# Routing a mixture of experts two chunks at a time, in groups of 2, 4 and 2 chunks, inside a one-core vision tower

## The chip, the cores and the metric

The kernel runs on one core of a Trainium2 chip, as one launch. The metric is the device time of the launch in microseconds (us), the median of several executions. The profile is one further execution, recorded by the hardware profiler. Its span goes from the first to the last instruction; its own time is a little longer.

The engines are TensorE (PE), VectorE (DVE), ScalarE (ACT), GpSimd (POOL) and SyncE (SP). Each works through its own instructions in order and waits on semaphores.

## The reference

The input is four images of 128 x 512. Patches of 8 x 8 give 1024 tokens of 64 numbers per image, 4096 in all.

```python
h = patches @ W.T + b + pos_embed                       # 4 x 1024 x 64
h = h + attn(layernorm(h))    # 8 heads of 8, each token sees 31 neighbours at distance 2
x = layernorm(h)
probs = softmax(x @ gate_w + gate_b)                    # 16 experts
top_probs, top_idx = top_k(probs, 2)                    # weights normalised to sum 1
hidden = silu(x @ w1[e]) * (x @ w2[e])                  # 128 wide, per expert
h = h + sum over the two experts of weight * (hidden @ w3[e])
```

The kernel computes only the two experts that each token picked.

## The kernel before

**Chunks and steps.** The tokens are cut into 8 chunks of 512 (half an image, the even or the odd frames), each of 4 tiles of 128 tokens. Chunk c is embedded in step c, gets queries, keys and values in step c+1 (`qkv`), its attention in step c+2 (`attend`), its projection, second layernorm, logits and top two in step c+3 (`finish`), and what is left of routing in step c+4 (`route`). So one step works on five chunks.

**The order of work** is written out by hand. A step has 64 slots, and each engine goes through the slots and issues what its table names for the slot: `PE_AT`, `ACT_AT`, `DVE_AT`, `POOL_AT` and `SP_AT` (lines 21 to 39), one dict for steps below `PAGES_STEP` and one from there on. A slot isn't a time; it only sets the order in each engine's queue, and semaphores do the rest.

**Attention of a chunk.** Per tile: scores (`score`, L589) into one of two PSUM banks, row maximum and subtraction on DVE (`centre`, L956 and L960), exp on ACT for two tiles at a time (L799), transposes of the probabilities (`turn_probs`, L604), copies (L827), products with V (`apply_probs`, L617). `divide` (L967, L970) divides by the sums. In the next step follow `turn_attn`, `project` (L639), `add_attention` (L977), `stats2` (L933 to L941), `normalise2` on POOL (L453 to L461), `split_x2` on DVE (L989, L991: a rounded part and the rest), `turn_x2`, `make_logits`, `pick_top`.

**Keys.** `spread_keys` (L336) has SP copy the keys of each head to a diagonal layout, 8 DMAs per chunk. The next scores wait for them.

**Routing.** Each token's row is written to a page of 128 rows that belong to one expert. `place_top` (L1012 to L1025) finds the indices of the top two and makes one-hot rows; `rank` (L671, L673) counts on TensorE how many earlier tokens took the same expert; `find_slots` (L1045 to L1086, 19 DVE instructions) turns this into a row number, with the room left in each expert's open page carried from chunk to chunk. This is done once per chunk. `scatter` (L479) writes a chunk's rows by 8 indirect DMAs from POOL. A group of four chunks shares one set of 48 pages (32 full ones and up to 15 partly filled, rounded up to fours), so there are 2 groups.

**Experts.** Pages are worked on in fours, called quads, 12 per group: load (L346), transposes (`turn_pages`, L688), up products with the high and low parts of w1 and w2 (`up`, L710, L711), silu (L854), product of the halves (L1108), transposes (`turn_hidden`, L718), down products (`down`, L725), copy out of bank `b_y` (`copy_y`, L1113), store (L353). `turn_hidden` and `down` share the bank `b_y`, so `turn_hidden` of a quad waits for `copy_y` of the quad before. Where the quads start, and how many slots apart, stands in `QUADS_FROM`.

**Combining.** `gather` (L489) fetches the results of a chunk by 8 indirect DMAs from POOL, at places from `GATHERS_FROM`, once the quads that can hold rows of the chunk are stored. `combine` on DVE (L1120 to L1128) weighs and adds them to the residual, `store` (L358) writes the chunk.

**Weights and zeroes.** ACT rounds w1 and w2 to a high part in step 1 (L903), POOL makes the low part in step 2 (`split_low`, L446), then clears the buffer `w12` (L449), from which ACT writes zeroes to the pages (`zero_pages`, L843).

**Warming products.** `fill` issues plain bf16 products (L522) with no use for their result: 4 ahead of the first patches' transposes and 17 ahead of the first embedding.

## Time and profile before

| what | before |
|---|---|
| median of 3 executions | 331.88 us (329.66 to 332.97) |
| the profiled execution: own time | 329.98 us |
| the profiled execution: span | 328.2 us |
| busy: PE, DVE, ACT, POOL | 228.5, 174.8, 136.5, 180.3 us |
| mean granted TensorE clock | 0.82 of full |
| read from HBM, written | 12.42 MB, 14.68 MB |

Busy time counts neither waits nor the issuing of plain DMAs. An indirect DMA of POOL counts as busy while POOL prepares it. In a row of a timeline the first number is the start in us from the start of the span, the second the duration; "[3.37 <-DVE slots L1078]" says that the engine stood idle for 3.37 us before and what ended the wait. "x4" means that a row merges four instructions. In a row of windows stand the stretch, its length, the busy time of PE, PE's weight loads, DVE, ACT and POOL, then the granted TensorE clock, the DMA engines' share and GB/s. A clock of 1.00 is TensorE's full 2.4 GHz, 0.50 is 1.2 GHz.

### The profile page before, as it was taken

The numbers are of one execution on the slowest core, as the hardware profiler recorded it, in microseconds if no ns is written. First come the engines' busy times: TensorE is split into PE (matmuls) and PEld (weight loads), VectorE is DVE, ScalarE is ACT, GpSimd is POOL, SyncE is SP. The second block draws the span as 40 slices with busy tenths as digits, with TensorE's granted clock in tenths as the row PEclk, the third lists the DMA queues.
The fourth block names the chain that finished last, engine by engine and source line by source line (L and its number), as shares of the span: only waits on it lengthen the run. The fifth ranks groups of instructions, "written<-read, shape, count | busy, mean of one in ns | idle before, by whom it ended". The sixth has DMA issues, their size and how long they took to land.

```text
span 328.2 us, 8542 instructions
## 1 busy us (share of the span) xinstructions
PE 228.5 (70%) x3218; PEld 152.0 (46%) x3218; DVE 174.8 (53%) x655; ACT 136.5 (42%) x222; POOL 180.3 (55%) x211
## 2 busy tenths in 40 slices
PE   1935969778589598596599989758978888860000
PEld 0313343534436336235357647647867777740000
DVE  6410818487496793893874795848221534252101
ACT  1504663707317237045268457542633444520000
POOL 7020795207627557267166236284777777777760
PEclk9985897959859789589599999995595999995555
DMA  6692209420311671301411512332254266533120
GB/s 68 113 184 49 16 20 281 142 18 26 67 8 35 158 310 45 40 26 42 122 51 30 146 54 74 99 94 76 81 154 112 60 172 174 120 74 73 27 44 16
DMA packets 75885, 28.71 MB, mean 87 GB/s; under 512 B 55813, under 2 KB 72774, under 8 KB 75334
## 3 DMA queue, kind: packets, MB, share of 16 engines
q1 hardware_dynamic: 71092, 15.56, 25.1%
q0 software_dynamic: 4096, 6.30, 6.9%
q10 hardware_dynamic: 658, 6.31, 4.6%
q8 instruction: 27, 0.44, 0.6%
q14 instruction: 12, 0.10, 0.1%
HBM read 12.42 MB, written 14.68 MB: 83 GB/s over the span
## 4 chain that ended last, share of the span: by engine, by line
PE 35%; DVE 27%; issue 11%; POOL 9%; ACT 8%; DMA 5%; SPq 2%; POOLq 0%; DVEq 0%; ACTq 0%
PE b_p L589 6%; PE b_h L710 4%; POOL taken L489 4%; PE b_y L718 4%; PE b_m L617 4%; DVE probs L960 3%; ACT silu L854 3%; PE b_h L711 3%; DVE smax L956 3%; PE b_s L522 2%; PE b_y L725 2%; POOL pages_x L479 2%; DVE page_out L1113 2%; PE b_s L568 2%; DVE stats L933 2%
## 5 line engine op out<-in xcount | busy, mean ns | idle before, releaser
L479 POOL DMA_INDIRECT pages_x<-xn_parts,slots x64 | 63.2, 988 | 33.0 <-issue 17.0
L489 POOL DMA_INDIRECT taken<-pages_y,slots x64 | 61.1, 955 | 19.8 <-issue 18.3
L453 POOL TENSOR_TENSOR rstd<-var,neg_half 128x4 f32<-128x4 f32 x16 | 16.6, 1034 | 81.8 <-DVE var L941 81.7
L589 PE MATMUL b_p<-k_diag,qT 128*32 128x496 f32 x256 | 42.4, 763 | 4.6 <-DVE probs L960 3.1
L1108 DVE TENSOR_TENSOR hidden<-silu,b_h 128x512 f32<-128x512 f32 x24 | 16.5, 687 | 41.6 <-ACT silu L854 41.5
L710 PE MATMUL b_h<-w_hi,pageT 128*128 x96 | 30.7, 345 | 2.7 <-ACT pageT L848 1.5
L725 PE MATMUL b_y<-w3s,hiddenT 128*128 x192 | 26.9, 287 | 1.5 <-ACT hiddenT L859 1.5
L711 PE MATMUL b_h<-w_lo,pageT 128*128 x96 | 27.6, 308 | 0.0
L725 PEld LDWEIGHTS b_y<-w3s,hiddenT 128*128 128x128 f32 x192 | 25.7, 208 | 2.8 <-issue 2.8
L710 PEld LDWEIGHTS b_h<-w_hi,pageT 128*128 128x128 f32 x96 | 20.6, 215 | 9.6 <-issue 9.3
L956 DVE TENSOR_REDUCE smax<-b_p 128x8 f32<-128x496 f32 x32 | 21.4, 669 | 3.4 <-PE b_p L589 3.0
L854 ACT ACTIVATE silu<-b_h 128x512 f32<-128x512 f32 x24 | 14.3, 598 | 20.5 <-PE b_h L711 20.5
L848 ACT CAST pageT<-b_t 128x512 fp32r<-128x512 f32 x24 | 14.1, 586 | 21.1 <-PE b_t L688 21.1
L718 PE MATMUL b_y<-ident,hidden 128*128 128x128 f32 x96 | 17.4, 309 | 7.6 <-DVE page_out L1113 6.8
L960 DVE TENSOR_TENSOR probs<-b_p,smax 128x496 f32<-128x496 f32 x32 | 21.6, 675 | 1.6
L827 ACT COPY probsT<-b_p 128x512 f32<-128x512 f32 x32 | 17.8, 582 | 10.4 <-PE b_p L604 5.8
L604 PE MATMUL b_p<-ident,probs 128*128 128x128 f32 x128 | 20.4, 282 | 0.9 <-ACT probsT L827 0.5
L711 PEld LDWEIGHTS b_h<-w_lo,pageT 128*128 128x128 f32 x96 | 20.9, 218 | 0.0
L799 ACT ACTIVATE probs<-probs 128x992 f32<-128x992 f32 x16 | 16.6, 1037 | 9.0 <-DVE probs L960 9.0
L859 ACT COPY hiddenT<-b_y 128x512 f32<-128x512 f32 x24 | 14.1, 587 | 13.4 <-PE b_y L718 13.0
L604 PEld LDWEIGHTS b_p<-ident,probs 128*128 128x128 f32 x128 | 14.1, 141 | 10.4 <-DVE probs L960 7.3
L688 PE MATMUL b_t<-ident,page_in 128*128 128x128 f32 x96 | 17.2, 308 | 1.1 <-DMA page_in<-pages_x 1.1
(131 smaller groups left out, 411.6 us busy)
## 6 DMA issues: line engine op xcount, KB each, us to landing
page_in<-pages_x SPq DMA_DIRECT2D x24, 256.0 KB, 3.3
pages_x<-w ACTq DMA_DIRECT2D x2, 2048.0 KB, 8.0
pages_y<-page_out SPq DMA_DIRECT2D x24, 128.0 KB, 2.3
w<-in_L_ffn_w_dram SPq DMA_DIRECT2D x4, 512.0 KB, 9.0
pages_x<-w ACTq DMA_DIRECT2D x2, 1024.0 KB, 9.8
patches<-in_x_dram SPq DMA_DIRECT2D x32, 32.0 KB, 2.6
k_diag<-kT SPq DMA_DIRECT2D x64, 16.0 KB
pages_x<-xn_parts,slots POOLq DMA_INDIRECT x64, 2.4
```

The lines of the kernel that those rows point to most:

```text
L479: pool.indirect_dma_start(out=pages_x[group_of(c)], out_offset=bass.IndirectOffsetOnAxis(ap=slots[:, c, m:m + 1], axis=0), in_=xn2_parts[: ...
L489: pool.indirect_dma_start(out=taken[:, c % 3, t, k], out_offset=None, in_=pages_y[group_of(c)][0:QUAD * PAGE * quads_of(c)], in_offset=bas ...
L589: ins = pe.matmul(dst[32 * g:32 * g + 32, :], qT[:, q0:q0 + 32], k_diag[:, :, q0:q0 + SPAN], start=True, stop=True)
L604: ins = pe.transpose(b_p[t % 2][:, 128 * k:128 * k + 128], probs[:, t, 2 * k:2 * k + 2].rearrange("p h k -> p (h k)"), ident[:])
L710: pe.matmul(dst, xT, w_hi[:, e].rearrange("p a h -> p (a h)"), start=True, stop=False)
L711: ins = pe.matmul(dst, xT, w_lo[:, e].rearrange("p a h -> p (a h)"), start=False, stop=True)
L718: ins = pe.transpose(b_y[:, PAGE * j:PAGE * j + PAGE], hidden[:, n % 2, j], ident[:])
L725: ins = pe.matmul(b_y[:, E * j:E * j + E], hiddenT[:, n % 2, PAGE * j:PAGE * j + PAGE], w3s[:, e].rearrange("p a o -> p (a o)"), start=Tru ...
L827: nc.scalar.copy(probsT[:, t % 2].rearrange("p k q -> p (k q)"), b_p[t % 2][:]).then_inc(p_copied, 1)
L854: nc.scalar.activation(silu[:, n % 2], h[:, :, 0], ACT.Silu).then_inc(silu_done, 1)
L956: nc.vector.tensor_reduce(smax[:, t], src, AX_X, ALU.max).then_inc(maxed, 1)
L960: nc.vector.tensor_tensor(probs[:, t, :, 0:SPAN], src, smax[:, t].unsqueeze(2).to_broadcast([128, H, SPAN]), ALU.subtract).then_inc(centre ...
```

## The change

- **Batches.** `BATCHES` groups the chunks as (0,1), (2,3), (4,5), (6), (7). `place_top`'s one-hot part, `rank`, `find_slots`, `weigh_top` and `exp_top` run once per batch, in the step that finishes its last chunk, over 8 tiles instead of 4 where the batch has two chunks. The indices (MAX_INDEX) are still found per chunk, now in `pick_top`.
- **The running sum over experts** in `find_slots`, so far a masked 17 x 17 product and a reduce, is one `tensor_tensor_scan` of 17 elements. `find_slots` has 16 instructions.
- **Groups** of 2, 4 and 2 chunks: 32, 48 and 32 pages, 28 quads instead of 24.
- **Order.** All tables are new. `PAGES_STEP` is 9 instead of 1. Scatters have a table of their own, `SCATTERS_FROM`. `xn2_parts` has four buffers instead of two.
- **Late down products.** From quad 16 (`TAIL_QUAD`) on, `down` writes to `b_s`, and `turn_hidden` waits only for ACT's copy of its own bank.
- **Warming products** go to `b_h`: 8, 4 and 3 around the first patches, 18, 2, 4, 4, 2 in the stages up to the embedding of chunk 1, 6 ahead of the first scores.
- **Keys of chunk 0**: four of the eight DMAs are issued by ACT.
- **Weights**: the two halves of the high part are rounded at (step, slot) (2, 6) and (3, 2), the low parts follow at (2, 23) and (3, 20), the clearing behind the second.

```diff
-    dict(centre=(1, 5, 10, 26), count_pages=4, page_ids=23, add_attention=28, stats2=30, weigh_top=32, split_x2=33,
+    dict(centre=(7, 25, 29, 38), count_pages=4, page_ids=17, add_attention=31, stats2=34, weigh_top=34, split_x2=43,
...
-GROUPS = ((0, 1, 2, 3), (4, 5, 6, 7))
-QUADS_FROM = ((7, 60, 22), (12, 14, 22))
-GATHERS_FROM = ((11, 47, 8), (16, 7, 1))
-COMBINE_AFTER = 35
-PAGES_STEP = 1
+GROUPS = ((0, 1), (2, 3, 4, 5), (6, 7))
+TAIL_QUAD = 16
+BATCHES = ((0, 1), (2, 3), (4, 5), (6,), (7,))
+QUADS_FROM = ((8, 56, 14), (11, 8, 19), (14, 44, 18))
+SCATTERS_FROM = ((5, 24, 6), (7, 26, 4), (8, 55, 7), (10, 40, 19), (12, 35, 16))
+GATHERS_FROM = ((12, 4, 12), (14, 62, 6), (18, 33, 4))
+COMBINE_AFTER = 18
+PAGES_STEP = 9
+FILL = {
+    0: dict(turn_tok=8, turn_patches=4, embed=3),
+    1: dict(turn_xn1=18, qk=2, v=4, turn_patches=4, embed=2),
+    2: dict(score=6)}
+HI_AT = ((2, 6), (3, 2))
+LOW_AT = ((2, 23), (3, 20))
...
+        def y_bank(n):
+            return b_s if n >= TAIL_QUAD else b_y
...
-                for h in range(H):
+                for h in range(H // 2 if c == 0 else H):
...
             def turn_hidden(n):
-                wait(pe, y_copied, n)
+                wait(pe, hid_copied, n)
+                wait(pe, y_copied, min(n, TAIL_QUAD))
                 pe.wait_ge(hid_done, n + 1)
...
+                if c == 0:
+                    act.wait_ge(k_copied, 1)
+                    for h in range(H // 2, H):
+                        act.dma_start(k_diag[DH * h:DH * h + DH, h, PAD:PAD + T],
+                                      kT[64 + DH * h:64 + DH * h + DH, :]).then_inc(k_spread, 16)
...
-                nc.vector.tensor_tensor(page_sums[:], page_line[:, X:].unsqueeze(1).to_broadcast([128, X + 1, X + 1]),
-                                        earlier[:], ALU.mult).then_inc(routing, 1)
-                nc.vector.tensor_reduce(page_line[:, 0:X + 1], page_sums[:], AX_X, ALU.add).then_inc(routing, 1)
+                nc.vector.tensor_tensor_scan(line, fresh[:], no_pages[:], 0.0 if n == 0 else page_line[:, n - 1, X:X + 1],
+                                             ALU.add, ALU.add).then_inc(routing, 1)
...
-                        if s == dve_at["route"]:
-                            find_slots(finish)
+                        if batch_ending(finish) is not None and s == dve_at["route"]:
+                            find_slots(batch_ending(finish))
```

Where DVE goes from the top two of chunk 0 to the tokens of the next chunk. Before (the slot finding starts at L1045 and goes on for 16 more rows behind the last one shown):

```order
L970 TENSOR_TENSOR attn<-b_m,inv_sum 128x256
L998 TENSOR_TENSOR logits<-b_p,gate_bias 128x64
L1003 MAX top<-logits 128x8 x4
L1007 TENSOR_TENSOR top_diff<-top 128x4
L1012 MAX_INDEX top_at<-top,logits 128x8 x4
L1015 CAST top_idx<-top_at 128x8
L1019 TENSOR_TENSOR hot<-iota_x,top_idx 128x128
L1025 TENSOR_TENSOR both<-hot 128x64
L1045 MEMSET page_line 128x1
L1047 TENSOR_TENSOR over<-b_m,room 128x16
L1049 TENSOR_TENSOR over_steps<-over,page_steps 128x64
```

Now, at the same place:

```order
L1013 TENSOR_TENSOR attn<-b_m,inv_sum 128x256
L1041 TENSOR_TENSOR logits<-b_p,gate_bias 128x64
L1046 MAX top<-logits 128x8 x4
L1050 MAX_INDEX top_at<-top,logits 128x8 x4
L988 TENSOR_TENSOR resid<-b_s,pos 128x256
```

The tokens (`resid<-b_s,pos`) stand directly behind the indices. One-hot rows and slot finding come only in the next step, behind chunk 1's indices, for both chunks.

Where DVE works on the third and fourth tile of a chunk's scores (`smax`, `probs`) and on the residual add of the chunk ahead (`resid<-b_m,resid`). Before:

```order
L956 TENSOR_REDUCE smax<-b_p 128x8
L960 TENSOR_TENSOR probs<-b_p,smax 128x8x62
L956 TENSOR_REDUCE smax<-b_p 128x8
L960 TENSOR_TENSOR probs<-b_p,smax 128x8x62
L977 TENSOR_TENSOR resid<-b_m,resid 128x256
L933 BN_STATS stats<-resid 128x6 x4
L938 BN_AGGR mv<-stats 128x2 x4
L941 TENSOR_SCALAR var<-mv 128x4
L989 CAST xn_parts<-xn 128x4x64
L991 TENSOR_TENSOR xn_parts<-xn,xn_parts 128x4x64
L967 RECIPROCAL inv_sum<-b_m 128x32
```

Now:

```order
L999 TENSOR_REDUCE smax<-b_p 128x8
L1003 TENSOR_TENSOR probs<-b_p,smax 128x8x62
L1020 TENSOR_TENSOR resid<-b_m,resid 128x256
L976 BN_STATS stats<-resid 128x6 x4
L981 BN_AGGR mv<-stats 128x2 x4
L984 TENSOR_SCALAR var<-mv 128x4
L999 TENSOR_REDUCE smax<-b_p 128x8
L1003 TENSOR_TENSOR probs<-b_p,smax 128x8x62
L1032 CAST xn_parts<-xn 128x4x64
L1034 TENSOR_TENSOR xn_parts<-xn,xn_parts 128x4x64
L1010 RECIPROCAL inv_sum<-b_m 128x32
```

The residual add and its statistics moved ahead of the fourth tile's maximum and subtraction.

POOL's last stretch, from the normalisation of the last chunk on (`pages_x` rows are scatters, `taken` rows gathers). Before:

```order
L461 TENSOR_TENSOR xn<-xn,rstd 128x256
L479 DMA pages_x<-xn_parts,slots 6144x128 x12
L489 DMA taken<-pages_y,slots 128x64
L479 DMA pages_x<-xn_parts,slots 6144x128
L489 DMA taken<-pages_y,slots 128x64 x63
```

Now, up to the first two scatters of chunk 7:

```order
L495 TENSOR_TENSOR xn<-xn,rstd 128x256
L514 DMA pages_x<-xn_parts,slots 4096x128 x5
L524 DMA taken<-pages_y,slots 128x64
L514 DMA pages_x<-xn_parts,slots 4096x128
L524 DMA taken<-pages_y,slots 128x64
L514 DMA pages_x<-xn_parts,slots 4096x128
L524 DMA taken<-pages_y,slots 128x64
L514 DMA pages_x<-xn_parts,slots 4096x128
L524 DMA taken<-pages_y,slots 128x64
L514 DMA pages_x<-xn_parts,slots 4096x128 x2
```

In all 16 scatters and 64 gathers stand there now, 13 and 64 before. Four gathers of chunk 0 stand ahead of the first scatter of chunk 7, and the other scatters of chunk 7 alternate with gathers of chunks 0 and 1.

## Rows read from the trace of the kernel before

**Rows 1.** The page: the chain that ended last, by engine.

```profile
PE 35%; DVE 27%; issue 11%; POOL 9%; ACT 8%; DMA 5%; SPq 2%; POOLq 0%; DVEq 0%; ACTq 0%
```

**Rows 2.** Timeline of POOL: first scatter of chunk 7, last gather. Start, duration in us.

```profile
228.03 0.96 POOL L479 DMA_INDIRECT pages_x<-xn_parts,slots  x1 [3.37 <-DVE slots L1078]
...
317.83 0.95 POOL L489 DMA_INDIRECT taken<-pages_y,slots  x1 [0.30 <-issue]
```

**Rows 3.** Timeline of DVE: one cycle, from one attention division to the next.

```profile
86.67 0.36 DVE L967 RECIPROCAL inv_sum<-b_m 128x32 f32<-128x32 f32 x1 [3.02 <-PE b_m L617]
...
88.95 0.20 DVE L1015 CAST top_idx<-top_at 128x8 f32<-128x8 uint32 x1
...
91.00 0.46 DVE L1055 TENSOR_TENSOR page_sums<-page_line,earlier 128x289 f32<-128x289 f32 x1
...
94.30 0.42 DVE L945 TENSOR_TENSOR resid<-b_s,pos 128x256 f32<-128x256 f32 x1
...
101.55 0.41 DVE L977 TENSOR_TENSOR resid<-b_m,resid 128x256 f32<-128x256 f32 x1
...
103.12 0.17 DVE L941 TENSOR_SCALAR var<-mv 128x4 f32<-128x4 f32 x1
...
105.74 0.29 DVE L989 CAST xn_parts<-xn 128x256 fp32r<-128x256 f32 x1 [1.97 <-POOL xn L461]
...
107.96 0.36 DVE L967 RECIPROCAL inv_sum<-b_m 128x32 f32<-128x32 f32 x1 [1.46 <-PE b_m L617]
```

**Rows 4.** Timeline of DVE: the divisions of chunks 5, 6 and 7.

```profile
154.71 0.42 DVE L970 TENSOR_TENSOR attn<-b_m,inv_sum 128x256 f32<-128x256 f32 x1
...
182.77 0.43 DVE L970 TENSOR_TENSOR attn<-b_m,inv_sum 128x256 f32<-128x256 f32 x1
...
204.16 0.42 DVE L970 TENSOR_TENSOR attn<-b_m,inv_sum 128x256 f32<-128x256 f32 x1
```

**Rows 5.** Timelines of PE and DVE at the start: warming products, last memset, first tokens.

```profile
7.28 1.86 PE L522 MATMUL b_s<-ident_bf 128*128 128x512 bf16 x4 [0.39 <-ACT tokWT L780]
...
10.76 6.10 PE L522 MATMUL b_s<-ident_bf 128*128 128x512 bf16 x17 [0.76 <-ACT patchT L785]
...
7.86 3.69 DVE L926 MEMSET k_diag<- 64x4352 f32 x1 [0.95 <-issue]
17.61 0.42 DVE L945 TENSOR_TENSOR resid<-b_s,pos 128x256 f32<-128x256 f32 x1 [6.06 <-PE b_s L544]
```

**Rows 6.** Timelines of POOL and DVE around POOL's clearing of w.

```profile
43.43 4.52 POOL L446 TENSOR_TENSOR w_lo<-w,w_hi 128x2048 fp32r<-128x2048 f32 x1
48.01 3.51 POOL L449 MEMSET w<- 128x4096 f32 x1
...
50.13 1.41 DVE L941 TENSOR_SCALAR var<-mv 128x4 f32<-128x4 f32 x1
```

**Rows 7.** Timeline of DVE: quads 7, 8, 15, 16 copied out; two windows.

```profile
228.88 0.42 DVE L1113 COPY page_out<-b_y 128x256 f32<-128x256 f32 x1
...
234.35 0.42 DVE L1113 COPY page_out<-b_y 128x256 f32<-128x256 f32 x1 [0.28 <-PE b_y L725]
...
265.81 0.42 DVE L1113 COPY page_out<-b_y 128x256 f32<-128x256 f32 x1
...
269.41 0.42 DVE L1113 COPY page_out<-b_y 128x256 f32<-128x256 f32 x1
...
220.00:240.00 20.00, 17.44 (x118) 15.38 (x119) 10.25 (x49) 9.20 (x14) 12.98 (x14) 0.57 0.28 79
...
260.00:280.00 20.00, 17.48 (x136) 15.33 (x136) 8.55 (x18) 9.67 (x17) 14.86 (x17) 1.00 0.61 154
```

**Rows 8.** The page, DMA issues: line, count, KB each, us from issue to landing.

```profile
pages_y<-page_out SPq DMA_DIRECT2D x24, 128.0 KB, 2.3
```

**Rows 9.** Timelines of SP and PE: the keys of chunk 1 and the scores behind them.

```profile
42.21 6.15 SPq L336 DMA_DIRECT2D k_diag<-kT  x8
...
49.86 3.37 PE L589 MATMUL b_p<-k_diag,qT 128*32 128x496 f32 x16 [1.38 <-DMA k_diag<-kT]
```

More of the change, by code:

```diff
@@ L40 @@
-ZERO_AT = ((2, 54), (5, 54))
-QUAD_AT = dict(turn=1, copy=1, up=5, silu=5, gate=13, flip=24, take=24, down=30, hand=36, store=61)
-GROUPS = ((0, 1, 2, 3), (4, 5, 6, 7))
-QUADS_FROM = ((7, 60, 22), (12, 14, 22))
-GATHERS_FROM = ((11, 47, 8), (16, 7, 1))
-COMBINE_AFTER = 35
-LAST_STEP = 18
-PAGES_STEP = 1
-FILL = (
-    dict(turn_patches=4, embed_patches=17),
-    dict(turn_xn1=9, turn_patches=22),
-    dict(score=24),
-    dict(),
-    dict())
+    dict(patches=58, keys=58),
+    dict(patches=13, keys=36))
@@ L97, in gathers_at, with batches_in, scatters, scatters_at @@
     return [(group, c, m) for group, c, m, at in GATHERS if at == SLOTS * step + slot]
+def batches_in(group):
+    return len([b for b in BATCHES if b[0] in group])
+def scatters():
+    out = []
+    for batch, (step, slot, every) in enumerate(SCATTERS_FROM):
+        for m in range(8 * len(BATCHES[batch])):
+            out.append((BATCHES[batch][m // 8], m % 8, SLOTS * step + slot + every * m))
+    return out
+SCATTERS = scatters()
+def scatters_at(step, slot):
+    return [(c, m) for c, m, at in SCATTERS if at == SLOTS * step + slot]
 def combines_at(step, slot, after):
@@ L758, in _ @@
                             make_logits(finish)
-                        if s == pe_at["rank"]:
-                            rank(finish)
+                        if batch_ending(finish) is not None and s == pe_at["rank"]:
+                            rank(batch_ending(finish))
                     if qkv is not None:
@@ L1075, in find_slots @@
+                nc.vector.tensor_tensor(picked[:, :, 0:tiles], hot[:, :, 0:tiles], slot_of[:, 0:tiles].unsqueeze(1).to_broadcast([128, 2, tiles, X]),
                                         ALU.mult).then_inc(routing, 1)
-                dve.wait_ge(routing, done + 11)
-                with nc.allow_low_precision(reason="whole numbers, at most one of a row is not zero"):
-                    nc.vector.tensor_reduce(slots[:, c].rearrange("p (k t) -> p k t", k=2), picked[:], AX_X,
-                                            ALU.add).then_inc(routed, 1)
@@ L1080, in find_slots @@
                 nc.vector.tensor_tensor(moved[:], moved[:], a, ALU.add).then_inc(routing, 1)
                 dve.wait_ge(routing, done + 12)
-                nc.vector.tensor_tensor(fill_at[:, 1], moved[:], total, ALU.add)
-                nc.vector.scalar_tensor_tensor(room[:, 1], page_line[:, X + 1:], float(PAGE), over[:], ALU.mult,
+                with nc.allow_low_precision(reason="whole numbers, at most one of a row is not zero"):
+                    nc.vector.tensor_reduce(slots[:, b, 0:2 * tiles].rearrange("p (k t) -> p k t", k=2), picked[:, :, 0:tiles], AX_X,
+                                            ALU.add).then_inc(routed, 1)
```

352 lines of the change are left out of this document (184 added, 168 removed).

## The prediction

> **What bounds the kernel now.** I read the page first, then the timelines of GpSimd (POOL), VectorE (DVE) and TensorE (PE), then the waits and the windows. On the page no engine is near full and the chain that ended last changes its engine all the time [rows 1]. So the kernel is read in two stages, parted by T, the moment when the slots of the last chunk are known: 227.8 us (the last slots reduce starts at 227.5).
>
> Behind T the POOL queue is the bound. Its first scatter of chunk 7 starts at 228.03, its last gather at 317.83, and between them stand 72 indirect DMAs (8 scatters, 64 gathers): 89.8 us / 71 = 1.26 us each, without a gap worth naming [rows 2]. From the start of the last gather to the end of the span (landing, three DVE instructions, store) it is 328.2 - 317.8 = 10.4 us. TensorE matters there only where it lets POOL wait.
>
> Ahead of T a cycle runs per chunk, 21.3 us from one reciprocal of the attention sums to the next (86.67 to 107.96) [rows 3]. DVE works through nearly all of it up to the residual add and its statistics, then comes a drain (exp, transposed probabilities, products) in which DVE mostly waits. Everything DVE has between the reciprocal and the fourth score maximum lengthens the cycle. The placing of the top two and the slot finding are in there: from 88.95 to 94.30, 5.35 us with the wait for the ranks [rows 3].
>
> **The change part by part**, against the profiled execution (span 328.2, its own time 329.98, 0.6% under the median 331.88).
>
> Ahead of T:
> - Slots for two chunks at once: in the steps that finish chunks 0, 2 and 4 the whole 5.35 us leaves DVE's row, though each still finds its top indices. 3 x 5.35 = -16.0.
> - A slotting itself: the 289-wide multiply and the reduce like it (0.5 us each with the gap) give way to one scan over 17 elements. The trace has no scan; the nearest 16- and 17-wide DVE rows are 0.17 to 0.2, the pair it replaces is 1.0, so 0.2 to 1.0; I take 0.2. For two chunks ten instructions grow by 64 or 128 elements; from 4 elements in 0.17 to 256 in 0.41 [rows 3] that is 0.06 per 64, in all 0.9, and four more small rank products 0.2. Three pairs +0.3 each, two singles -0.6 each: -0.3.
> - The fourth score quarter now stands behind the residual add and its statistics on DVE (second piece of order above). These took from 101.55 to 103.29, 1.7 us, inside the drain [rows 3]; now they lie ahead of it. Both ends: 0 (the drain also held the normalised copy, whose split started at 105.74 and was waited for) and 1.7. Some comes back, as this copy is ready earlier, so I take 1.0. Six steps: +6.0.
> - The first pages: they entered beside chunk 6's attention, whose cycle was 182.8 - 154.7 = 28.1 against 21.4 for the next, which held three groups of four pages (quads) [rows 4]. Now quads begin one step later, with their rows long scattered, so that cycle falls towards the 21.3 of [rows 3]; I leave 1.2 of the gap standing for times at half clock: -5.6. The next one holds a fourth quad, 3.6 at the later rate [rows 7], less TensorE's spare: +3.3.
> - Start: 17 warming products stood between the first patches and their embedding, 6.1 us; DVE waited 6.06 there for the first tokens, its last memset being over at 11.55 [rows 5]. Now three stand there, under ScalarE's copy. Tokens can come at 11.6 instead of 17.6: -6.0. The 18 new products ahead of the first xn1 transpose have some 5 us of cover (the sum, the statistics, three POOL instructions). At the 0.46 us of the first four [rows 5] they take 8.3, at half of that 4.2. Bounds: -6.0 and -2.7; as twelve products run before the patches, I take -6.0.
> - Half of the low weights and the zeroing of w on POOL now come right behind the normalised copy of chunk 0, just as DVE wants to split that copy. Rows: a tiny DVE instruction, else 0.17, took 1.41 us and ended when POOL's memset did, while the BN statistics beside the same memset kept their time [rows 6]. So some DVE instructions stand still during a long POOL one. If the split is such a one it waits up to 4.5 us [rows 6], of which the split has some 2 us in hand. Bounds 0 and 4.5; I take 1.5, between the no-hold and the 2.5 that would be left, less 0.8 for a shorter wait on the keys there [rows 9]: +0.7.
> - First keys: ScalarE issues four of the eight DMAs, about 3 us (SP needs 6.15 for eight [rows 9]), ahead of its copies of V, which wait for products meanwhile: 0, or +1.
> - Page tables, page counts, scatter order: they lie beside the drain or in POOL's idle time. Cover gone, a page count costs its 0.6 us.
>
> The Trainium skill, "SBUF — State Buffer", section "SBUF: two separate sides", says that VectorE and GpSimd take a shared port pair as an exclusive lock for a whole instruction, and names VectorE instructions in a two-port mode, or with two SBUF inputs against a GpSimd one that reads SBUF. It speaks against the change: both instructions of the split would be of these kinds. By the rule the port term would be the upper bound, 4.5; by the undisturbed BN statistics beside the memset alone it would be 0.
>
> Sum ahead of T: -16.0 - 0.3 + 6.0 - 5.6 + 3.3 - 6.0 + 0.7 = -17.9. T moves from 227.8 to 209.9.
>
> Behind T:
> - POOL: three scatters of chunk 6 are still behind T, as gathers of chunk 0 stand among them (third piece of order), so 75 indirect DMAs remain instead of 72: 3 x 1.26 = +3.8. A gather now comes first; quad 7 is copied out just ahead of the last slotting, so its rows lie in memory by T and POOL starts about 1 us earlier: -1.0.
> - Pages: 28 quads instead of 24, as three groups need 32 + 48 + 32 pages; behind T are 20 instead of 16. POOL reaches the first gather of group 1 after 27 DMAs, T + 33.5; it needs the first eight quads of that group stored. At full clock a quad takes 3.6 us, at half clock 5.5 [rows 7], and TensorE was at half clock for most of 220 to 240 (mean 0.57), at full one in 260 to 280 [rows 7]. With quad 8 out at T + 6 and three more at 5.5, the eighth is out at T + 37 and stored 3 us later (2.3 of them the store [rows 8]): POOL would wait 6. All at full clock: T + 34, a wait of 0.5. I take 3. After that 48 gathers take 60 us, and 12 quads 43, so POOL does not wait again.
> - The own bank for late down products: the transposes of the hidden rows no longer wait for DVE's copy (0.42 us a quad [rows 7]) of the quad before. Twelve quads x 0.42 = 5 us off TensorE's row; they lie beside POOL's gathers: 0, and at most the 3 us of the wait above.
>
> Behind T: 3.8 - 1.0 + 3 = +5.8. In all 328.2 - 17.9 + 5.8 = 316.1 us of span, 317.9 us of execution. At the level of the median of before, which is 1.9 us above its profiled run, this is 319.8: I forecast **320**, 3.6% less.
>
> **The rivals.**
> - A, larger gain: the add costs nothing (6 us back) and the split isn't held (1.5). For it: DVE's idle time of 1.97 and 1.46 in the drain shows that two chains end there together, and the add shortens one. Against: the reciprocal still waits for exp and the products. 320 - 6 - 1.5 = 312.5, with a tail at full clock 310.
> - B, the keys take over: without slotting a cycle is 21.3 - 5.35 + 1.0 = 17 us, and the next scores need the keys, whose eight issues take 6 us from the copied keys on; they made TensorE wait 1.38 once [rows 9]. Three zeroing transfers now fall beside them. If each short cycle is held up 2.5 us: 327.5, and this is near the 1%. Against: even then only one wait is on the trace.
> - C, slower: TensorE keeps half clock through the tail. The first late quad at T + 6, nineteen more at 5.5 (104.5), 3 of store, seven gathers (8.8) and 10.4: T + 132.7 = 342.6 of span, 346 at the median's level. For it: row 220 to 240, and more idle gaps around T. Against: from 260 to 280 the same loop ran at full clock. With q us per quad the end is T + 28.2 + 19q: from q = 4.1 TensorE and no longer POOL ends the kernel, from 4.75 it is slower than before.
> - D, no gain worth measuring: the pair of chunks saves its 16 us, but the queue order makes the last POOL work start no earlier, as nine scatters of chunk 5 stand ahead of the last normalisation: 11 us more there, 331. Against: by the rows they end a few us before that normalisation is due.
>
> **How the numbers follow.** My forecast 0.55, A 0.22, B 0.11, C 0.04, D 0.08. About 1% (3.3 us) is what a measurement of this kernel can tell from no change. Faster by over 1%: the forecast, A and most of B, 0.87; within 1%: rest of B and most of D, 0.08; slower: C and a tail of D, 0.05. The range takes in A's 310 and B's 328.
>
> **What would show it.** Right: T near 210; intervals between divisions of 17 to 19 us in the steps that finish chunks 0, 2, 4 and 23 in those between; the first tokens near 11.6; 75 indirect DMAs behind T at 1.26 us with one gap of 0 to 6 before the gathers of chunk 2; a split of chunk 0 that starts late beside w_lo. Wrong: keys named as what the scores wait for in every cycle, gaps in POOL's tail over 10 us, or late quads over 4.1 us apart.

## The result and the profile after

| what | before | after |
|---|---|---|
| median | 331.41 us (329.66 to 332.97, 4 executions) | 325.08 us (319.28 to 327.66, 4 executions) |
| profiled execution: own time, span | 329.98, 328.2 us | 327.66, 325.9 us |
| busy: PE, DVE, ACT, POOL | 228.5, 174.8, 136.5, 180.3 us | 236.1, 164.8, 141.4, 179.1 us |
| mean granted clock | 0.82 | 0.88 |

The ratio of the times is 0.9715 (95% interval 0.9644 to 0.9787): faster, by 2.8% where 3.6% was forecast. The ratio, here and below, compares only the executions within 1.5% of the fastest of their kernel (two of these four), while the medians, which take in all, lie 1.9% apart. The profiled execution of after is 2.6 us above the median of its four. Behind T stands what was forecast; T came too late: 220.5 us instead of 209.9 (the end of the last slots reduce; the table below has its start).

The chain that ended last, on the page of after (as [rows 1]): the keys' transfers and SyncE's issues (SPq) are in it now.

```profile
PE 36%; DVE 25%; ACT 11%; issue 10%; POOL 7%; DMA 5%; SPq 4%; ACTq 1%; POOLq 0%; DVEq 0%
PE b_h L740 5%; PE b_p L628 5%; POOL taken L524 5%; DVE probs L1003 4%; DVE smax L999 3%; PE b_h L741 3%; SPq L372 3%; PE b_s L760 3%; DMA k_diag<-kT 3%; PE b_p L639 2%; ACT silu L900 2%; PE b_h L554 2%; PE b_y L749 2%; PE b_m L651 2%; ACT pageT L894 2%
```

Behind T, timeline of POOL after (as [rows 2]): the first gather of chunk 0 at T, the first gather of chunk 2 with its wait, the last gather.

```profile
220.51 0.98 POOL L524 DMA_INDIRECT taken<-pages_y,slots  x1 [2.66 <-issue]
...
256.15 0.94 POOL L524 DMA_INDIRECT taken<-pages_y,slots  x1 [1.44 <-DMA pages_y<-page_out]
...
315.49 0.94 POOL L524 DMA_INDIRECT taken<-pages_y,slots  x1 [0.30 <-issue]
```

From the first to the last start are 95.0 us for 74 steps; less the gap of 1.4, 1.26 to 1.27 us each, as before. The last gather starts 10.4 us ahead of the end, as before. From T to the end: 105.7 us against 100.7, +5.0; forecast +5.8.

Windows of after (as [rows 7]): TensorE had a clock of 0.93 right behind T (0.57 in the same window before), so the slow quads that were to make the gap 3 us did not come.

```profile
220.00:240.00 20.00, 17.48 (x125) 14.79 (x125) 6.51 (x21) 9.51 (x17) 14.91 (x16) 0.93 0.48 132
```

Ahead of T, each cycle goes from one RECIPROCAL of the attention sums to the next, as in [rows 3]. This table is made from those rows of DVE's timelines (and the slots reduce for T), of all kernels that the text compares; S is a cycle that holds a slot finding in the changed kernel; the last column but one holds two, for chunks 6 and 7. "Forecast" is before plus the terms of the prediction (T is 0.5 lower than in its text, as it starts from 227.5).

| us | to chunk 0 | c1 | c2 | c3 S | c4 | c5 S | c6 | c7 S | to T | T |
|---|---|---|---|---|---|---|---|---|---|---|
| before | 46.3 | 17.6 | 22.8 | 21.3 | 22.8 | 23.4 | 28.1 | 21.4 | 23.8 | 227.5 |
| forecast | 40.3 | 19.3 | 18.5 | 22.6 | 18.5 | 24.7 | 18.2 | 24.1 | 23.2 | 209.4 |
| after | 42.2 | 17.5 | 16.4 | 25.1 | 25.6 | 23.0 | 17.3 | 27.9 | 25.3 | 220.2 |
| a_again | 42.2 | 18.2 | 16.4 | 23.9 | 26.2 | 25.8 | 16.9 | 27.3 | 25.0 | 221.9 |
| e4_single | 42.9 | 17.3 | 21.1 | 24.5 | 24.2 | 21.6 | 21.6 | 26.8 | 25.0 | 225.0 |
| e3_quarter | 42.8 | 19.5 | 16.7 | 24.5 | 24.5 | 23.3 | 19.3 | 27.8 | 25.4 | 223.8 |
| e1_zero | 41.9 | 18.8 | 16.3 | 25.1 | 19.8 | 22.6 | 16.4 | 29.3 | 24.9 | 215.1 |
| e2_port | 41.9 | 15.5 | 16.4 | 24.2 | 24.4 | 24.3 | 18.5 | 28.0 | 25.0 | 218.2 |
| e7_zero_port | 42.4 | 15.4 | 16.5 | 24.5 | 20.7 | 23.9 | 17.0 | 28.1 | 24.9 | 213.3 |
| e8_zero2 | 42.7 | 15.2 | 16.5 | 26.1 | 18.5 | 23.5 | 18.2 | 27.9 | 25.4 | 213.9 |

Two of the three cycles freed of the slotting (c2, c6) are shorter than forecast. The third, c4, is 7 us longer. In it stands this row of TensorE's timeline (as [rows 9]), the chain of waits that leads to it, and ScalarE's issues of the zeroes beside it:

```profile
108.36 3.53 PE L628 MATMUL b_p<-k_diag,qT 128*32 128x496 f32 x16 [6.35 <-DMA k_diag<-kT]
```

```profile
97.68 1.93 SPq L372
99.61 0.04 issue
99.66 0.62 SPq L372
100.28 0.04 issue
100.32 0.79 SPq L372
101.11 0.46 issue
101.57 6.66 DMA k_diag<-kT
108.23 0.14 issue
108.36 3.53 PE b_p L628 x16
```

```profile
99.36 0.33 ACTq L889 DMA_DIRECT2D pages_x<-w  x1
...
99.72 0.72 ACTq L889 DMA_DIRECT2D pages_x<-w  x1
```

One issue of a key transfer took 1.93 us instead of 0.63, and the last one landed 6.66 us after its issue, behind 3 MB of zeroes issued some 2 us before it. The scores waited 6.35 us. On VectorE the wait for them is 5.3 us:

```profile
110.30 0.67 DVE L999 TENSOR_REDUCE smax<-b_p 128x8 f32<-128x496 f32 x1 [5.34 <-PE b_p L628]
```

The wait costs a second time. TensorE's granted clock was 0.50 from 104 to 112, and the 16 score products behind the wait took 3.53 us; in e10_late_quads below, where they hardly waited and the clock was 1.00, they took 1.87.

### The profile page after: what moved, and what is told of

Its sections match the earlier page's. It is cut to its first block, busy times and chain, and to the rows that moved or that the text cites. A ratio compares the mean times of both kernels' runs of the same rounds, so it can differ in the third digit from the quotient of the medians.

```text
span 325.9 us, 8821 instructions
## 1 busy us (share of the span) xinstructions
PE 236.1 (72%) x3343; PEld 159.8 (49%) x3343; DVE 164.8 (51%) x580; ACT 141.4 (43%) x231; POOL 179.1 (55%) x211
## 4 chain that ended last, share of the span: by engine, by line
PE 36%; DVE 25%; ACT 11%; issue 10%; POOL 7%; DMA 5%; SPq 4%; ACTq 1%; POOLq 0%; DVEq 0%
PE b_h L740 5%; PE b_p L628 5%; POOL taken L524 5%; DVE probs L1003 4%; DVE smax L999 3%; PE b_h L741 3%; SPq L372 3%; PE b_s L760 3%; DMA k_diag<-kT 3%; PE b_p L639 2%; ACT silu L900 2%; PE b_h L554 2%; PE b_y L749 2%; PE b_m L651 2%; ACT pageT L894 2%
## 5 line engine op out<-in xcount | busy, mean ns | idle before, releaser
L524 POOL DMA_INDIRECT taken<-pages_y,slots x64 | 61.4, 960 | 23.0 <-issue 21.6
L487 POOL TENSOR_TENSOR rstd<-var,neg_half 128x4 f32<-128x4 f32 x16 | 16.4, 1026 | 87.4 <-DVE var L984 87.4
L628 PE MATMUL b_p<-k_diag,qT 128*32 128x496 f32 x256 | 39.6, 721 | 13.8 <-DMA k_diag<-kT 7.1
L1155 DVE TENSOR_TENSOR hidden<-silu,b_h 128x512 f32<-128x512 f32 x28 | 19.2, 686 | 48.9 <-ACT silu L900 48.9
L740 PE MATMUL b_h<-w_hi,pageT 128*128 x112 | 31.9, 315 | 7.6 <-ACT pageT L894 4.7
L741 PE MATMUL b_h<-w_lo,pageT 128*128 x112 | 29.3, 290 | 0.0
L740 PEld LDWEIGHTS b_h<-w_hi,pageT 128*128 128x128 f32 x112 | 21.4, 192 | 13.4 <-issue 13.1
L900 ACT ACTIVATE silu<-b_h 128x512 f32<-128x512 f32 x28 | 16.7, 598 | 25.7 <-PE b_h L741 25.7
L894 ACT CAST pageT<-b_t 128x512 fp32r<-128x512 f32 x28 | 16.5, 588 | 23.0 <-PE b_t L718 23.0
L999 DVE TENSOR_REDUCE smax<-b_p 128x8 f32<-128x496 f32 x32 | 21.3, 667 | 8.6 <-PE b_p L628 8.4
L839 ACT ACTIVATE probs<-probs 128x992 f32<-128x992 f32 x16 | 16.5, 1028 | 18.4 <-DVE probs L1003 18.4
L1003 DVE TENSOR_TENSOR probs<-b_p,smax 128x496 f32<-128x496 f32 x32 | 21.6, 675 | 1.6
L639 PE MATMUL b_p<-ident,probs 128*128 128x128 f32 x128 | 19.8, 287 | 2.6 <-DVE probs L1003 2.6
L554 PE MATMUL b_h<-ident_bf 128*128 128x512 bf16 x51 | 16.8, 476 | 4.9 <-ACT v_span L860 2.7
L628 PEld LDWEIGHTS b_p<-k_diag,qT 128*32 128x32 f32 x256 | 7.4, 127 | 26.2 <-issue 16.0
L760 PE MATMUL b_y<-w3s,hiddenT 128*128 x128 | 17.6, 283 | 3.5 <-ACT hiddenT L905 3.5
L905 ACT COPY hiddenT<-b_y 128x512 f32<-128x512 f32 x28 | 16.4, 586 | 6.8 <-PE b_y L749 6.7
## 6 DMA issues: line engine op xcount, KB each, us to landing
pages_x<-w ACTq DMA_DIRECT2D x1, 1024.0 KB, 11.2
```

The lines of the kernel that those rows point to most:

```text
L524: pool.indirect_dma_start(out=taken[:, c % 3, t, k], out_offset=None, in_=pages_y[group_of(c)][0:QUAD * PAGE * quads_of(c)], in_offset=bas ...
L554: pe.matmul(b_h[:, 0:512], ident_bf[:], ident_bf[:].unsqueeze(1).to_broadcast([128, 4, 128]), start=True, stop=True)
L628: ins = pe.matmul(dst[32 * g:32 * g + 32, :], qT[:, q0:q0 + 32], k_diag[:, :, q0:q0 + SPAN], start=True, stop=True)
L639: ins = pe.transpose(b_p[t % 2][:, 128 * k:128 * k + 128], probs[:, t, 2 * k:2 * k + 2].rearrange("p h k -> p (h k)"), ident[:])
L740: pe.matmul(dst, xT, w_hi[:, e].rearrange("p a h -> p (a h)"), start=True, stop=False)
L741: ins = pe.matmul(dst, xT, w_lo[:, e].rearrange("p a h -> p (a h)"), start=False, stop=True)
```

## The experiments

All are the changed kernel with one edit unless said otherwise. Medians are of six or twelve executions. The changed kernel's own median over all its ten executions (four above, six in a_again) is 325.75 us, 319.3 to 329.7; differences below are against that. The kernel before has 330.93 over the 56 executions beside them. The changed kernel's ten executions have a standard deviation of 3.2 us, so by my estimate six executions against these ten are uncertain by about 3 us either way. Smaller differences of medians are too small to tell from none; what an edit does to a wait is read from the profiles. The runs come from four chips, on which the kernel before has medians of 330.1 to 331.9.

**a_again, the changed kernel once more.**

> The changed kernel once more, unaltered, on the chip of the next three, since its first four executions lay between 319.3 and 327.7 us. If the profiled execution of 327.7 was only an unlucky one, the same cycles appear again and the clock or the wait for the keys of chunk 4 differs: median 321 to 326; a wait for those keys above 4 us again if the zeroes cause it.

325.92 us (321.6 to 329.7); ratio to before 0.9788 (0.9719 to 0.9857). The wait for the keys of chunk 4 is there again, and c5 took 25.8 instead of 23.0 with the same instructions. A single profile tells a cycle of this stage to 2 or 3 us only.

**e1_zero, the zeroes elsewhere.**

```
-ZERO_AT = ((4, 43), (5, 59), (4, 13))
+ZERO_AT = ((4, 13), (6, 10), (8, 10))
```

> The changed kernel with the zeroing transfers of the pages issued elsewhere in ScalarE's queue (4,13), (6,10), (8,10), none close before a spreading of keys. In the changed kernel TensorE waited 6.35 us for the keys of chunk 4 after the division at 101.6, with 3 MB of zeroes on their way, and the cycle took 25.6 us. Theory (the zeroes hold up the keys): the wait falls to 1.5 to 2.5, that cycle to 20 to 22, T moves from 220.5 to about 216, time -3 to -5 us against the changed kernel. Rival (the eight issues on SP, which start only when the last scores of the chunk before are done, are late by themselves): the wait stays above 4 and the time within 1 us.

The wait is 1.28 us instead of 6.35 and c4 takes 19.8: the zeroes were its cause.

```profile
104.11 3.18 PE L628 MATMUL b_p<-k_diag,qT 128*32 128x496 f32 x16 [1.28 <-DMA k_diag<-kT]
```

T is 5.1 us earlier in the profile. The median is 323.65 (320.0 to 327.7), 2 us less, under the 3 to 5 expected and, by itself, too small to tell from none. The gap before the gathers of chunk 2 was 1.2 us, so nothing is lost there. But TensorE stood still once in c4, in the middle of a run of products:

```profile
116.26 0.88 PE L651 MATMUL b_m<-v_span,probsT 128*32 128x18 f32 x56
119.74 0.26 PE L651 MATMUL b_m<-v_span,probsT 128*32 128x18 f32 x8 [2.60 <-issue]
```

**e2_port, w_lo behind the split.** One line in `split_low`, ahead of the subtraction:

```
+                wait(pool, lo_made, n)
```

> The changed kernel with the second w_lo subtraction on GpSimd held back until VectorE has split the first chunk's normalised rows. Theory (the split stood still beside the subtraction, 4.59 us for an instruction of 0.4): the CAST takes 0.3 to 0.6 us, the logits of chunk 0 come 4 us earlier, of which the cycle 60.2 to 76.5 keeps 1 to 4. Rival (DVE waits for the exponentials and the sums there anyway): the CAST is short again and the time is the same within 1 us.

Timelines of POOL and DVE in the changed kernel around the split of chunk 0, then DVE's here:

```profile
52.76 4.52 POOL L479 TENSOR_TENSOR w_lo<-w,w_hi 128x2048 fp32r<-128x2048 f32 x1
...
52.84 4.59 DVE L1032 CAST xn_parts<-xn 128x256 fp32r<-128x256 f32 x1 [1.12 <-POOL xn L495]
57.47 0.42 DVE L1034 TENSOR_TENSOR xn_parts<-xn,xn_parts 128x256 fp32r<-128x256 f32 x1
```

```profile
52.76 0.29 DVE L1033 CAST xn_parts<-xn 128x256 fp32r<-128x256 f32 x1 [1.11 <-POOL xn L496]
53.09 0.43 DVE L1035 TENSOR_TENSOR xn_parts<-xn,xn_parts 128x256 fp32r<-128x256 f32 x1
```

The hold was 4.3 us and c1 keeps 2.0 of it by these two profiles. The five profiles with w_lo held back have c1 at 15.1 to 15.5, the seven without it (other than e3_quarter, whose edit moves the copy itself) at 17.3 to 18.8. The median is 323.91 us (318.2 to 327.7), 1.8 less, by itself too small to tell from none.

**e3_quarter, the fourth scores back in front.**

```
-    dict(score=(2, 8, 11, 20), turn_attn=9, project=16, ...      # PE_AT
+    dict(score=(2, 8, 11, 15), turn_attn=9, project=16, ...
-    dict(centre=(7, 25, 29, 38), ...                             # DVE_AT
+    dict(centre=(7, 25, 29, 30), ...
```

> The changed kernel with the fourth quarter of the scores back ahead of the residual add on VectorE and ahead of the projection on TensorE, as in the kernel before. My prediction priced the later place at +1.0 us a step over six steps: by it this kernel is 4 to 6 us faster than the changed one. Second theory (the late quarter also delays the keys of the next chunk, which wait for the last scores): the wait for keys falls too, 6 to 10 us faster. Rival (the normalised copy, which this makes later, ends the cycle together with the probabilities): 0, or 2 us slower.

All three were wrong or too small: 329.13 us (325.5 to 333.8, twelve executions), 3.4 us slower, and the ratio to before is 0.9939 (0.9899 to 0.9979). The keys' wait stayed. By the table c1 and c6 grew by 2 us each, c2 by 0.4. In c1 the normalised copy comes 1.0 us later, counted from the reciprocal: its CAST, held by POOL in both kernels, starts at 54.48 instead of 52.84. The products behind it then ran at half clock (1.09 instead of 0.63 us for the first four). In c6, which neither keys nor slots disturb, DVE took 6.96 us from the first maximum to the fourth difference and 6.55 from there to the next reciprocal in the changed kernel, 6.02 and 9.60 here. With the fourth scores in front, TensorE's projection, transposes, queries, keys and values stand behind them, in the drain; and the copy comes 14.3 us after the reciprocal instead of 13.7:

```profile
165.56 0.29 DVE L1032 CAST xn_parts<-xn 128x256 fp32r<-128x256 f32 x1 [2.91 <-POOL xn L495]
165.89 0.43 DVE L1034 TENSOR_TENSOR xn_parts<-xn,xn_parts 128x256 fp32r<-128x256 f32 x1
170.60 0.36 DVE L1010 RECIPROCAL inv_sum<-b_m 128x32 f32<-128x32 f32 x1 [4.29 <-PE b_m L651]
```

But the clock differs too. TensorE had 0.50 from 158 to 161 here and 1.00 at the same point of c6 in the changed kernel. The second pair of scores shows it, there and here:

```profile
157.00 1.04 PE L628 MATMUL b_p<-k_diag,qT 128*32 128x496 f32 x8
```

```profile
157.77 1.79 PE L628 MATMUL b_p<-k_diag,qT 128*32 128x496 f32 x8 [0.25 <-DVE probs L1003]
```

With the projection and the transposes behind them it cost TensorE 1.7 us, and c6 grew by 2. So the time says that the earlier place costs; how much of that is the order itself and how much the clock that came with it stays open.

**e4_single, every chunk slotted alone.**

```
-BATCHES = ((0, 1), (2, 3), (4, 5), (6,), (7,))
+BATCHES = tuple((c,) for c in range(CHUNKS))
```
with `SCATTERS_FROM` split so that each scatter keeps its slot.

> The changed kernel with all chunks slotted singly, everything else (groups, places of scatters, fills, banks) as it is. It costs three slot findings more, 5.1 us each on VectorE, less about 0.9 us that a finding for two costs more. Theory A (VectorE's row sets the cycles, as my prediction had it): +12 to +15 us against the changed kernel, T near 234. Theory B (in the cycles without slotting the keys take over, so that little of the 5.1 was gained): +3 to +8 us, with the waits for keys gone from TensorE's rows.

330.83 us (328.4 to 335.2, twelve executions): the two-chunk slots are worth 5.1 us, not 16. With this one edit the kernel is no faster than the one before (ratio 0.9978, 0.9937 to 1.002). Theory B's size is right; its reason holds for one cycle only. By the table, c2 and c6 gain 4.7 and 4.3 from the slots for two. c4 gains nothing: here the keys are all issued ahead of the zeroes (102.6 against 104.9) and TensorE does not wait for them, and in the changed kernel that wait takes it all. c3, c5 and c7, which keep a finding, are 0.6 to 1.4 longer in the changed kernel's profile, which is within what a single profile can tell.

**e7_zero_port, both edits.**

> The changed kernel with both edits of the first two experiments: zeroes issued elsewhere, and the second w_lo subtraction held back until the split is done. In their profiles the one took 5.8 us off the cycle of chunk 4 and the other 2.0 us off that of chunk 1. Theory (both lie on the path to the last slots): T 7 to 8 us ahead of the changed kernel's, near 213, time -5 to -8 us. Rival (TensorE's quads behind T are waited for once T is early): the gap before the gathers of chunk 2 grows by what T gained, and the time stays within 2 us.

321.61 us (317.4 to 323.7), 4.1 less, clear of the noise but short of the 5 to 8 expected; T 213.3. The gap before the gathers of chunk 2 is 1.85 us: the rival is out. c4 still has its stop, now 3.58 us:

```profile
112.19 0.90 PE L652 MATMUL b_m<-v_span,probsT 128*32 128x18 f32 x56
116.67 0.26 PE L652 MATMUL b_m<-v_span,probsT 128*32 128x18 f32 x8 [3.58 <-issue]
```

**e8_zero2, both edits with the zeroes in the cycles that hold a slot finding** (`ZERO_AT = ((4, 13), (5, 2), (7, 2))`).

> The kernel of the double edit (second w_lo held back) with the 3 MB and the last 2 MB of zeroes issued at the start of the steps whose cycle holds a slot finding, (5,2) and (7,2), where TensorE and ScalarE wait for VectorE anyway. In the double edit the zeroes at (6,10) still held TensorE up once: 3.58 us named issue in the middle of the products with V, while the DMA engines moved 420 GB/s and TensorE's own instruction transfers stood among them. Theory (that gap is the instruction fetch behind the zeroes): it goes, the cycle of chunk 4 falls from 20.7 to 16.5 to 17.5, T from 213.3 to about 210, time -3 to -4 us against the double edit, near 318. Rival (the gap has another cause, or the zeroes hold the patches and the slotting step instead): the cycle of chunk 4 stays at 20 or that of chunk 3 grows by as much; time the same within 1.

The stop is gone, c4 takes 18.5:

```profile
115.00 1.04 PE L652 MATMUL b_m<-v_span,probsT 128*32 128x18 f32 x64
```

But c3, now beside the zeroes, grew by 1.6 and c6 by 1.2, so T is no earlier. In c3 the keys are late in the same way: the last is issued at 74.2, behind the first zeroes at 73.9, and lands 6.8 us later. TensorE asks for them only at 79.5, as that cycle holds the slot finding, and waits 1.60:

```profile
81.14 3.53 PE L629 MATMUL b_p<-k_diag,qT 128*32 128x496 f32 x16 [1.60 <-DMA k_diag<-kT]
```

320.89 us (316.2 to 323.3), ratio to before 0.965 (0.9572 to 0.9729). It has the lowest median measured, 4.9 us under the changed one; from e7_zero_port it can't be told, so the time is the rival's and the 3 to 4 us did not come.

**e5_bank, no own bank** (`TAIL_QUAD = 28`).

> The changed kernel with the down products of all quads in the bank that the transposes of hidden rows use, as in the kernel before. My prediction: the own bank takes 0.42 us off each of 12 late quads, 5 us, beside GpSimd's gathers, so its worth is 0 and at most 3 us. Theory: quads behind T 4.0 to 4.1 us apart instead of 3.65; quad 15 out 3 us later, the gap before the gathers of chunk 2 grows from 1.4 to about 4.5, time +1 to +4. Rival (nothing waits for the quads): +0 to +0.5.

The median is 330.08 us, but its executions lie at 318.4, 319.7 and four at 329.6 to 331.7. Up to T this kernel issues the same instructions as the changed one, and the profile is of an execution of 330.55 us. It has T at 222.6 (a_again 221.9), and behind T 106.3 us against 106.0, with quads 16 to 27 copied out 3.71 us apart on average against 3.67. By the profile the bank is worth 0.3 us, so what made this execution long is not the bank; the medians can't decide more. The theory is out, as quads did not come 4 us apart; the rival's +0 to +0.5 is what the profile shows.

**e6_start, the old numbers of warming products.**

```
-    0: dict(turn_tok=8, turn_patches=4, embed=3),
-    1: dict(turn_xn1=18, qk=2, v=4, turn_patches=4, embed=2),
-    2: dict(score=6)}
+    0: dict(turn_patches=4, embed=17),
+    1: dict(turn_xn1=9, turn_patches=22),
+    2: dict(score=24)}
```

> The changed kernel with the warming products of the kernel before: 4 and 17 ahead of the first embedding, 9 and 22 in the next step, 24 ahead of the first scores. Theory (the 17 stand ahead of the first tokens, 6.06 us of wait before): the first tokens come near 17.6 instead of 12.0, the division of chunk 0 near 46.7 instead of 42.5, time +4 to +6. Rival (the gain is lost before the keys and the first scores): the division of chunk 0 within 1 us.

342.22 us (330.5 to 346.4), far over both. And it is no way back. The 9, 22 and 24 stand in the table of the kernel before, but in rows that `PAGES_STEP = 1` makes it pass over: its trace has 21 warming products, the 4 and the 17 of [rows 5], the changed kernel's 51, this one's 76. So only the 17 undo a part of the change. First tokens at 15.2 instead of 12.0 (17.6 was expected; the 17 took 4.61 us here and 6.10 before), and then the 22 and the 24, which neither kernel has, put the division of chunk 0 at 54.3, 12.1 late:

```profile
9.79 4.61 PE L554 MATMUL b_h<-ident_bf 128*128 128x512 bf16 x17
...
27.08 7.25 PE L554 MATMUL b_h<-ident_bf 128*128 128x512 bf16 x22 [1.81 <-ACT v_span L860]
...
36.03 5.35 PE L554 MATMUL b_h<-ident_bf 128*128 128x512 bf16 x24
```

So warming products at the start stand on the path nearly at their full length. That holds for the changed kernel's own as well: the 6 ahead of the first scores are products that the kernel before does not have.

**e9_warm, e8_zero2 with warming products in the gaps of c3 and c5**: 10 ahead of each of the first two rankings, 6 ahead of the attention transposes, 4 ahead of the page ids, 4 ahead of the third scores.

> The kernel before this one, with idle products added where TensorE waits in the steps with a slot finding: 10 ahead of each of the first two rankings, 6 ahead of the attention transposes, 4 ahead of the page ids and 4 ahead of the third scores behind it. In the changed kernel the granted clock fell to 0.50 in 86-91 and 127-132 after stretches in which TensorE was busy for a fifth or less, and the cycle of chunk 5 took 23.0 in one profile and 25.8 in another. Theory (the half clock makes these cycles 2 to 3 us longer, and activity in the gaps keeps it full): clock 1.00 in them, cycles of chunks 3 and 5 at 21.5 to 22.5 instead of 24 to 25.8, time -4 to -5 us, and a narrower spread. Rival (VectorE's own row sets these cycles): within 1 us, or slower by what the products delay.

323.19 us (319.3 to 324.4), 2.3 over e8_zero2, hardly to be told from none; the 4 to 5 us of gain did not come. In c5 the clock was full until 135 and the cycle took 23.3 against 23.5. In c3 the first scores ran at half clock all the same, and the 14 products behind them stood in the way of the page ids (3.46 us of wait on VectorE), 27.3 against 26.1.

**e10_late_quads, the first quads later** (`QUADS_FROM`: (9, 50, 11) for (8, 56, 14)).

> The changed kernel with the first eight quads issued later, from (9,50) every 11 slots instead of from (8,56) every 14, so that at most two of them lie in the cycle of chunk 7 instead of four. My prediction gave that cycle 24.7; it took 27.9, with 13.8 us from the last centring to the division where other cycles have 6 to 8. Theory (the quads between the probabilities lengthen the drain by 2 us each): that cycle falls to 22 to 25. What stands in doubt is whether it pays: the eight quads must be done anyway before the ninth, so T moves earlier by 0 to 5 and the gap before the gathers of chunk 2 grows by as much; time within 2 us. Rival (the cycle is long for another reason, such as half clock): it stays above 27.

342.20 us (338.8 to 344.4): wrong by 15. c7 fell to 25.0, as expected, but from there to T it took 31.9 instead of 25.3, and POOL waited for the rows of chunk 0:

```profile
236.99 0.98 POOL L524 DMA_INDIRECT taken<-pages_y,slots  x1 [21.55 <-DMA pages_y<-page_out]
```

This kernel also shows the border of the keys' wait. Its zeroes stand at the same slots as in the changed one, but its keys were issued a little earlier (timelines of SP and ACT, then TensorE's scores):

```profile
93.29 6.13 SPq L372 DMA_DIRECT2D k_diag<-kT  x8
...
99.24 0.33 ACTq L889 DMA_DIRECT2D pages_x<-w  x1
...
102.23 1.87 PE L628 MATMUL b_p<-k_diag,qT 128*32 128x496 f32 x16 [0.57 <-DMA k_diag<-kT]
```

The last of eight issues began about 98.8, ahead of the zeroes, and the wait was 0.57. In the changed kernel, a_again, e2_port, e3_quarter, e5_bank and e6_start at least the last key issue came behind the first zeroes, and TensorE's wait in c4 was 4.8 to 6.5 in each.

**e11_best, the version that the runs seemed to point to**: w_lo held back, `ZERO_AT = ((4, 13), (4, 30), (7, 2))`, and scatters of chunk 6 from (10, 2) every 6 slots instead of (10, 40) every 19.

> The version that the runs point to: the second w_lo subtraction held back until the split is done, all zeroes well ahead of a spreading of keys that the next scores need soon ((4,13), (4,30) and (7,2)), and six of the eight scatters of chunk 6 ahead of the last normalisation, where GpSimd waited 9 us for the variance, instead of four of them beside and three behind T. Theory: cycle of chunk 4 at 16.5 to 17.5 (25.6 in the changed kernel, 20.7 and 18.5 in the two double edits), T near 210; 72 indirect DMAs behind T, but GpSimd then reaches the gathers of chunk 2 earlier while quad 15 comes some 33 us after T as before, so of the 3.8 us of the scatters only what is left of the gap is won and the gap grows to 4 to 6; time 317 to 320, 2 to 2.5% under the changed kernel. Rival (the zeroes now hold up the keys of chunk 3, whose issues took 8.2 us beside 4 MB of them): the cycle of chunk 3 grows to 27 or more and the time stays at 321 to 323.

325.56 us (322.9 to 328.5), above both expectations, a loss of 4 to 5 to the two kernels it was built from. The zeroes did what they should: c3 to c6 took 24.5, 18.5, 22.8, 16.6, and chunk 7's division came at 184.1, 10.9 earlier than in the changed kernel. Then T took 31.1 us instead of 25.3. POOL's queue shows it: the last scatters of chunk 5 now stood behind the first of chunk 6, which waits for its slots, and eleven scatters ran ahead of the last normalisation.

```profile
190.52 0.95 POOL L515 DMA_INDIRECT pages_x<-xn_parts,slots  x1 [7.15 <-DVE slots L1128]
...
203.15 0.96 POOL L515 DMA_INDIRECT pages_x<-xn_parts,slots  x1 [0.30 <-issue]
204.12 1.05 POOL L488 TENSOR_TENSOR rstd<-var,neg_half 128x4 f32<-128x4 f32 x1
```

In the changed kernel that last row is this, with 9 us of idle time before it:

```profile
209.22 1.04 POOL L487 TENSOR_TENSOR rstd<-var,neg_half 128x4 f32<-128x4 f32 x1 [9.03 <-DVE var L984]
```

This is rival D of the prediction, made by my own edit.

## Why the prediction was right, and where it was wrong

The time fell inside the range and on the right side, 5 us above the forecast. Behind T the steps held. Ahead of T several missed: T moved by 7.3 us instead of 17.9 in the profile. The two largest misses, 11 and 9 us, were of opposite sign, so that the time came as near as it did is in good part luck.

- **Slots for two, -16.0: the step that failed.** It let 5.35 us leave VectorE's row three times and counted each in full. Undone alone, it is worth 5.1 us (e4_single). In c2 and c6 4.7 and 4.3 us came, in c4 it went into the keys' wait and the half clock behind it. That is rival B's mechanism with twice its price (5.3 us on VectorE, not 2.5), in one cycle instead of three. In c4 the changed kernel is even 1.4 longer than e4_single. That T is 4.8 earlier and not 7.6 lies in c3, c5 and c7, which single profiles do not settle. I had the three transfers of zeroes beside the keys in view, and priced them from a wait of 1.38 [rows 9] that had no zeroes beside it.
- **The fourth score quarter, +6.0: wrong sign.** Undone, it costs 3.4 us (e3_quarter), so the later place is a gain, by the table mostly in c1 and c6 and not 0.6 in each step. I weighed VectorE's row alone. The normalised copy comes earlier, which c1 shows with 1.0 us. TensorE's projection and products now run beside the fourth centring and no longer in the drain; that this pays is argued and not shown, as the clock differed in c6. Rival A had half of this (the add costs nothing). This error of 9 hid most of the one above.
- **Slotting itself, -0.3.** The scan took 0.20 to 0.25 us, as taken.
- **First quads, -5.6, and the fourth quad, +3.3.** c6 came at 17.3 (forecast 18.2). c7 took 27.9 instead of 24.1, with 13.8 us of drain where the cycles before have 6 to 8; with no quad finished in it (e10_late_quads) it still takes 25.0, but with a clock of 0.50 in its last 6 us. What of c7's length is the quads and what the clock stays open.
- **Start, -6.0.** The first tokens came at 12.0, 5.6 earlier, the division of chunk 0 4.1 earlier: the second tokens' embedding came 5.9 earlier (26.2 instead of 32.1), but then six warming products of 2.04 us stand ahead of the first scores, where the kernel before has none. The prediction had no term for them. No wait for the keys stands ahead of these scores in this profile.
- **The port, +1.5 in +0.7.** The CAST stood still for 4.3 of the 4.5 us that [rows 6] gave as the bound; 2.0 reached the path (e2_port; 2.8 between the means of all profiles with and without the hold), where 2.5 was the most I left. I took a middle between two mechanisms where one of them had to be right. The Trainium skill, "SBUF — State Buffer", section "SBUF: two separate sides", has this as an exclusive lock for a whole instruction; the trace agrees: the CAST of 0.29, begun 0.08 us behind POOL's subtraction, took 4.59 and ended 0.15 us behind it.
- **Cycles c3 and c5, unchanged but for +1.3.** c3 took 25.1 for 22.6. Page ends, page counts and top weights now stand among the centrings there, 1.6 us of VectorE's row between 85.1 and 91.1; the prediction put the page counts beside the drain. TensorE had half clock for parts of both cycles (0.54 from 86 to 91); e9_warm, which raised the clock in c5, gained 0.2 there. Why c3 takes 24 us and more in all these kernels, e4_single too, stays open beyond that.
- **Behind T, +5.8: +5.0.** 75 indirect DMAs at 1.26 as forecast; the gap was 1.4, not 3, since quads came 3.7 apart from the start and not 5.5. The own bank: 0.3 by the profile, 0 as forecast.
- Rival C did not come (clock 0.93 in 220 to 240). Rival D did not come in the change.

## What to carry to other kernels

Work taken out of the busiest engine's row pays only as far as the next thing of that cycle is early: before counting it, look for what each shortened cycle waits for, and for large transfers that another queue issues within a few us of the small ones on the path. When instructions swap places on one engine, redo the row of every engine that feeds the same end; here VectorE's row said +6 and the run said -3. Look at the granted clock of both profiles before a difference of a cycle is put down to the order. And before a number is called the old one, count the instructions in the old trace; a table can hold rows that never run. And a transfer that has no due time belongs where the engines wait for something else, ahead of the small urgent ones or long before them, not just in front.

## What the runs showed of the hardware

- Small transfers behind large ones: eight key transfers of 16 KB for chunk 4 that were all issued before 3 MB of zeroes from another engine's queue cost no wait beyond 0.57 us (e10_late_quads, e4_single); with at least the last of them issued after the first zeroes it was 4.8 to 6.5 us (six profiles). In e8_zero2 and e9_warm the keys of chunk 3 landed just as late, 6.7 to 6.8 us after the last issue, and the wait was 1.6 and 2.2, as TensorE asked later; the zeroes themselves landed 9.3 and 11.2 us after their issue in the changed kernel. In c4 a border of about 1 us in the issue decides over 5 us of time. The executions of the changed kernel and of e5_bank spread from 318 to 332 us, those of e7_zero_port and e8_zero2 from 316 to 324. This fits, but only one execution of each was profiled, and e1_zero, without the wait, has 327.7 too.
- TensorE stood still for 2.60 and 3.58 us between the 56th and 57th product of one run, named issue, with zeroes on their way (e1_zero, e7_zero_port), and not at all with the zeroes elsewhere (e8_zero2). In both the transfers of that stretch held one of kind "instruction"; in e8_zero2 they held two, without zeroes beside them and without a stop. The Trainium skill, "Runtime: NRT & Kernel Launch", section "Instruction fetch mechanics", says that each engine's sequencer fetches its next instructions over a DMA queue of its own, in blocks, mostly hidden; that a block came late behind the zeroes fits, and no run isolates it.
- The same instructions gave c5 as 23.0 us in one execution and 25.8 in another; the granted clock of 127 to 132 was 0.88 in the one and 0.50 in the other. Behind the wait of 4.8 to 6.5 us for the keys, the 16 score products took 3.53 or 3.54 us in all six profiles; in e10_late_quads they took 1.87. The granted clock was 0.50 in the changed kernel, from 104 on, with TensorE idle, and 1.00 in e10_late_quads.
